# Two attention layers rewritten: fp32r parts, head pairs in row halves, queries in halves

## The diff under test

Queries and keys are cut into two fp32r parts. Three combinations and one padding slot fill 64 rows, so two heads lie in the two row halves of the array; the maxima go into the padding slot. A unit is now two heads and 512 queries, 16 units in all, all pairs of the first half of the queries first. VectorE reduces the tiles of two heads in one instruction; ScalarE takes the exponential of one head at a time, from a ring of three banks; the value products of two key tiles and two heads are issued together into four column groups of one bank, and a product with a constant matrix folds the two key tiles together and turns them back. All transitory score tiles, transposed maxima and outputs share a ring of two slots of two banks. GpSimd's queue issues the loads and the DMA of the maxima.

```diff
-PARTS = 3
-Q_SLOT = [0, 0, 0, 1, 1, 2]
-K_SLOT = [0, 1, 2, 0, 1, 0]
-SLOTS = len(Q_SLOT)
-KS = SLOTS * HD
-KM = KS + PARTS
+PARTS = 2
+PAIRS = HEADS // 2
+SLOTS = 3
+ROW = 64
...
-AHEAD = 3
-EARLY0, EARLY1 = 17, 30
-LEAD = 12
+LEAD = 6
...
+    pt = sb("pt", [P, 4, 2, HALF], F32, A_ + 8 * K)
+
+    q0_t = sb("q0_t", [P, PAIRS, T], F32R, C_)
+    k0_t = sb("k0_t", [P, PAIRS, T], F32R, D_)
+    q1_t = sb("q1_t", [P, PAIRS, T], F32R, C_)
+    k1_t = sb("k1_t", [P, 2, T], F32R, 68 * K)
...
-    units0 = [(op, m, hf) for m in range(2) for op in range(2) for hf in range(2)]
-    split0 = split_parts("qk0", [(parts[2 * m + op], hf) for op, m, hf in units0])
+    units0 = [(1, 0, 0), (1, 1, 0), (1, 0, 1), (1, 1, 1), (0, 0, 0), (0, 1, 0), (0, 0, 1), (0, 1, 1)]
...
+    items0 = [(1, 0, 1, 0, 2), (0, 0, 1, 0, 1), (1, 1, 2, 0, 2), (0, 1, 2, 0, 1), (1, 2, 4, 0, 2), (0, 2, 4, 0, 1),
+              (1, 4, 8, 0, 2), (0, 4, 8, 0, 1), (0, 0, 8, 1, 2)]
...
+    def store_rows(eng, scr, part, rows, cols, op, s_done):
+
+        for dst, src in (((0, 3, 2), 0), ((1, 2, 1), 1)) if op == 0 else (((0, 2, 1), 0), ((2, 3, 1), 1)):
+            n = len(range(*dst))
+            eng.dma_start(scr[rows, dst[0]:dst[1]:dst[2], cols],
+                          part[rows, src:src + 1, cols].bitcast(F32).broadcast_to([rows.stop - rows.start, n, cols.stop - cols.start]))\
+               .then_inc(s_done, 16)
+
+    def load_rows(eng, dst, par, c0, c1, cols, scr, s_done):
+
+        eng.dma_start(dst[ROW * par:ROW * par + ROW, c0:c1, cols],
+                      scr[HD * c0:HD * c1, :, cols].rearrange("(p d) s t -> (d s) p t", d=HD)).then_inc(s_done, 16)
...
+    LOAD0_AT = {-1: (0, 1, 2, 3), 0: (4, 5), 1: (6, 7), 3: (8,)}
...
+    def attention(tag, causal, q_t, k_t, operands, loads, v_ready, extra_pool):
+        shared = k_t.shape[1] == 2
+        units = [(p, qh) for qh in range(2) for p in range(PAIRS)]
...
+        for u, (p, qh) in enumerate(units):
+            for qt in range(4):
+                keys = P * (4 * qh + qt + 1) if causal else T
+                for kh in range(-(-keys // HALF)):
+                    tiles.append((u, qt, kh, min(HALF, keys - HALF * kh)))
             send.append(len(tiles))
...
+        due = [0] * len(tiles)
+        later = NS
+        for i in reversed(range(len(tiles))):
+            due[i] = later = min(tstart[tiles[i][0]] - LEAD, later - 1)
+        ring = [(due[i], 1, "scores", i) for i in range(len(tiles))]
+        rows_at = [due[send[u] - 1] + 2 for u in range(NU)]
+        ring += [(rows_at[u], 2, "rows", u) for u in range(NU)]
+        out_at = [tstart[u + 1] + 3 for u in range(NU)]
+        ring += [(out_at[u], 0, "out", u) for u in range(NU)]
+        ring.sort()
...
+                loads(pool, -1)
+                for v in range(NU):
                     b = v % 2
+                    p, qh = units[v]
                     pool.wait_ge(s_neg, v + 1)
                     if v >= 2:
                         pool.wait_ge(s_nmT, v - 1)
+                    nm = nmd[:, b, :].rearrange("p (m q) -> p m q", m=2)
+                    pool.tensor_copy(nmp[:, b, :, 0, :], nm).then_inc(s_nm, 1)
+                    pool.wait_ge(s_nm, 2 * v + 1)
+                    pool.tensor_tensor(nmp[:, b, :, 1, :], nm, nmp[:, b, :, 0, :].bitcast(F32), ALU.subtract)\
+                        .then_inc(s_nm, 1)
+                    loads(pool, v)
+                    pool.wait_ge(s_nmE, v + 1)
+                    pool.dma_start(q_t[SLOTS:SLOTS + 97:32, p, HALF * qh:HALF * qh + HALF], nmt[:, b, :])\
+                        .then_inc(s_nmR[b], 16)
+                    extra_pool(pool, v)
...
+                def slot_free(n):
+                    if n >= 2:
+                        _, _, kind, i = ring[n - 2]
+                        if kind == "scores":
+                            pe.wait_ge(s_max, i + 1)
+                        elif kind == "rows":
+                            pe.wait_ge(s_nmE, i + 1)
+                        else:
+                            pe.wait_ge(s_at, i + 1)
+
+                def scores(n, i):
+                    u, qt, kh, w = tiles[i]
+                    p, qh = units[u]
                     if i == 0 or tiles[i - 1][0] != u:
+                        operands(pe, u)
+                    slot_free(n)
                     diag = causal and HALF * kh + w == P * (4 * qh + qt + 1)
+                    for par in range(2):
+                        rows = slice(ROW * par, ROW * par + ROW)
+                        m = pe.matmul(PS[:, 2 * (n % 2) + par, 0:w],
+                                      q_t[rows, p, HALF * qh + P * qt:HALF * qh + P * qt + P],
+                                      k_t[rows, keys_of(p), HALF * kh:HALF * kh + w], start=True, stop=not diag)
                     if diag:
+                        for par in range(2):
+                            m = pe.matmul(PS[:, 2 * (n % 2) + par, w - P:w], ident_b[:], mask_b[:, 0, :],
+                                          start=False, stop=True)
                     m.then_inc(s_s, 1)
...
+                def out_tiles(n, u):
+                    p, qh = units[u]
+                    slot_free(n)
+                    pe.wait_ge(s_oE, u + 1)
                     for i in range(4):
+                        rows = slice(0, 64 if causal and qh == 0 and i == 0 else P)
+                        m = pe.matmul(PS[:, 2 * (n % 2), 64 * i:64 * i + 64], o_t[rows, u % 2, P * i:P * i + P],
+                                      fold[rows, :], start=True, stop=True)
                     m.then_inc(s_oT, 1)
...
+                def scores_t(s):
                     u, kt, q0 = steps[s]
+                    p, qh = units[u]
+                    if s == tstart[u]:
+                        pe.wait_ge(s_nmR[u % 2], 16 * (u // 2 + 1))
+                    if s >= 1:
+                        pe.wait_ge(s_e, 2 * s - 1)
+                    for par in range(2):
+                        rows = slice(ROW * par, ROW * par + ROW)
+                        m = pe.matmul(PS[:, 4 + (2 * s + par) % 3, q0:HALF], k_t[rows, keys_of(p), P * kt:P * kt + P],
+                                      q_t[rows, p, HALF * qh + q0:HALF * qh + HALF], start=True,
+                                      stop=not (causal and P * kt >= HALF * qh))
+                    if causal and P * kt >= HALF * qh:
+                        for par in range(2):
+                            m = pe.matmul(PS[:, 4 + (2 * s + par) % 3, q0:q0 + P], ident_b[:], mask_b[:, 1, :],
+                                          start=False, stop=True)
+                    m.then_inc(s_T, 1)
+
+                def pv(g):
+                    u, kt, _ = steps[2 * g]
+                    p, qh = units[u]
+                    pe.wait_ge(s_e, 4 * g + 4)
                     if kt == 0 and u >= 1:
                         pe.wait_ge(s_oE, u)
+                    for odd in range(2):
+                        q0 = steps[2 * g + odd][2]
+                        for par in range(2):
+                            j = 2 * odd + par
+                            w = VW * ((2 * par + p // 4) if shared else (8 * par + p))
+                            m = pe.matmul(PS[32 * j:32 * j + 32, 7, q0:HALF], vaug[:, kt + odd, w:w + 32],
+                                          pt[:, (2 * g + odd) % 4, par, q0:HALF], start=kt == 0,
+                                          stop=s_last(u, kt), skip_group_check=True)
                     m.then_inc(s_pv, 1)
...
+                for s in range(-len(tiles), NS + 4):
+                    if 0 <= s < NS:
+                        scores_t(s)
+                    while n < len(ring) and ring[n][0] <= s:
+                        _, _, kind, i = ring[n]
+                        if kind == "scores":
+                            scores(n, i)
+                        elif kind == "rows":
+                            max_rows(n, i)
+                        else:
+                            out_tiles(n, i)
+                        n += 1
+                    if 2 <= s < NS + 2 and s % 2 == 0:
+                        pv((s - 2) // 2)
...
+                    if 0 <= s < NS:
+                        q0 = steps[s][2]
+                        if s % 2 == 0 and s >= 4:
+                            act.wait_ge(s_pv, (s - 4) // 2 + 1)
+                        act.wait_ge(s_T, s + 1)
+                        for par in range(2):
+                            act.activation(pt[:, s % 4, par, q0:HALF], PS[:, 4 + (2 * s + par) % 3, q0:HALF],
+                                           ACT.Exp, scale=0.25).then_inc(s_e, 1)
...
+                def normalise(n, v):
+                    p, qh = units[v]
                     dve.wait_ge(s_oT, v + 1)
+                    o = PS[:, 2 * (n % 2), 0:256].rearrange("p (t m w) -> p t m w", t=4, w=32)
                     if v >= 2:
                         dve.wait_ge(s_at, v - 1)
                     dve.reciprocal(rden[:, v % 2, :, :], o[:, :, :, HD]).then_inc(s_rd, 1)
```

(166 more changed lines are left out.)

387 lines of the change are left out of this document (100 added, 287 removed).

## The program it belongs to

```python
scores = jnp.einsum('bhqd,bhkd->bhqk', q, k) * SCALE      # first
attn = jax.nn.softmax(scores, axis=-1)
out = jnp.einsum('bhqk,bhkd->bhqd', attn, v)
...
K = jnp.repeat(K, h // g, axis=1)                          # second
scores = jnp.where(causal[None, None], scores, -jnp.inf)
```

## The kernel as it stood

| | us |
|---|---|
| median of 3 runs | 963.96 (963.59 to 964.18) |
| the profiled execution's span | 961.7 |
| TensorE busy in it | 852.2 |
| VectorE busy | 607.0 |
| ScalarE busy | 451.8 |
| GpSimd busy | 310.7 |

### One profiled run, no edit

One profiled execution on the slowest core, in us unless ns is written; L12 is line 12 of the kernel. 1 busy time (PEld: TensorE's weight loads), 2 busy tenths in 40 slices (PEclk: granted clock), 3 DMA queues, 4 the chain that ended last, 5 costly groups with the idle time before them and its releaser, 6 DMA issues.

```text
span 961.7 us, 12240 instructions
## 1 busy us (share of the span) xinstructions
PE 852.2 (89%) x4392; PEld 521.8 (54%) x4392; DVE 607.0 (63%) x1082; ACT 451.8 (47%) x662; POOL 310.7 (32%) x321
## 2 busy tenths in 40 slices
PE   6788999999958999992938999985999999999995
PEld 5512222222237877772823344335788888888884
DVE  6697888888156777767757777706644444444444
ACT  3305666666846565562212564584423333333323
POOL 6001111110023635535300131113135556555632
PEclk9958999999988999996956999997899999999998
DMA  4750040500000200000074010000110110110001
GB/s 133 177 127 4 2 132 2 67 2 1 2 1 1 90 1 1 1 2 0 33 169 161 2 34 3 1 1 2 66 57 10 66 66 1 66 66 1 1 0 44
DMA packets 21420, 38.36 MB, mean 40 GB/s; under 512 B 5200, under 2 KB 15120, under 8 KB 19824
## 3 DMA queue, kind: packets, MB, share of 16 engines
q1 hardware_dynamic: 19488, 20.14, 9.2%
q0 software_dynamic: 1728, 17.37, 4.9%
q10 hardware_dynamic: 144, 0.07, 0.0%
HBM read 30.81 MB, written 6.55 MB: 39 GB/s over the span
## 4 chain that ended last, share of the span: by engine, by line
PE 67%; DVE 19%; ACT 4%; issue 4%; POOL 2%; DMA 2%; SPq 1%; ACTq 0%; DVEq 0%; POOLq 0%
PE PS L520 36%; DVE mx L925 10%; PE PS L819 9%; PE PS L789 8%; PE PS L855 7%; DVE stats L316 1%; DMA ka<-scr_k 1%; DVE f_g L1337 1%; POOL rstd L330 1%; DVE h_lo L1348 1%; PE PS L806 1%; SPq L698 1%; PE PS L420 1%; DVE parts L570 1%; ACT pt L893 1%
## 5 line engine op out<-in xcount | busy, mean ns | idle before, releaser
L925 DVE TENSOR_REDUCE mx<-PS 128x1 f32<-128x512 f32 (+1 forms) x448 | 258.7, 627 | 76.2 <-PE PS L789 54.2
L893 ACT ACTIVATE pt<-PS 128x1024 f32<-128x1024 f32 (+1 forms) x224 | 200.3, 932 | 124.2 <-PE PS L855 76.6
L789 PE MATMUL PS<-ka,qa 96*128 96x512 bf16 (+1 forms) x448 | 159.3, 405 | 26.8 <-DMA ka<-scr_k 16.5
L1791 DVE TENSOR_TENSOR m_glo<-m_g,m_ghi 128x512 fp32r<-128x512 f32 x64 | 82.5, 1290 | 127.7 <-ACT m_ghi L1771 127.7
L855 PE MATMUL PS<-qa,ka 99*128 99x512 bf16 (+1 forms) x448 | 129.0, 366 | 6.4 <-DVE mx L925 5.4
L789 PEld LDWEIGHTS PS<-ka,qa 96*128 96x128 bf16 x448 | 40.8, 103 | 171.2 <-DVE mx L925 138.6
L1807 POOL TENSOR_TENSOR m_sw<-m_s,wb 128x512 f32<-128x512 f32 x64 | 82.7, 1293 | 136.7 <-ACT m_s L1637 112.3
L1637 ACT ACTIVATE m_s<-PS 128x512 f32<-128x512 f32 x64 | 38.3, 598 | 166.2 <-PE PS L520 166.2
L819 PE MATMUL PS<-pt,vaug 128*32 128x512 f32 (+3 forms) x896 | 109.8, 562 | 0.4 <-ACT pt L893 0.4
L762 POOL CAST nmp<-nmd 128x16 bf16<-128x16 f32 x16 | 3.1, 196 | 308.5 <-DVE nmd L931 226.8
L520 PE MATMUL PS<-xhi,w_hi 128*128 128x512 f32 x256 | 100.8, 394 | 0.0
(11 more groups left out here) (242 smaller groups left out, 1412.4 us busy)
## 6 DMA issues: line engine op xcount, KB each, us to landing
stage<-in_w_f POOLq DMA_DIRECT2D x9, 1536.0 KB, 7.2
qa<-scr_q SPq DMA_DIRECT2D x96, 64.0 KB, 3.6
ka<-scr_k SPq DMA_DIRECT2D x30, 128.0 KB, 4.5
scr_q<-parts SPq DMA_DIRECT2D x4, 768.0 KB, 4.7
scr_k<-parts SPq DMA_DIRECT2D x3, 768.0 KB, 3.9
stage<-in_w_a POOLq DMA_DIRECT2D x1, 1088.0 KB, 5.3
x_res<-in_x SPq DMA_DIRECT2D x2, 512.0 KB, 4.8
wraw<-in_w_attn SPq DMA_DIRECT2D x1, 1024.0 KB, 8.0
```

The source lines that it names most:

```text
L789: m = pe.matmul(PS[:, i % s_banks(i), 0:w], qbuf[g % NB][0:KS, qh, hl, P * qt:P * qt + P], kb[0:KS, kx, HALF * kh:HALF * kh + w], start=Tr ...
L893: act.activation(pt[:, pair % 6, :, q0:HALF], PS[:, 2 + 2 * pr:4 + 2 * pr, q0:HALF], ACT.Exp, scale=0.25).then_inc(s_e, 1)
L925: dve.tensor_reduce(mx[:, u % 2, 4 * hl + qt, kh:kh + 1], PS[:, i % s_banks(i), 0:w], AX.X, ALU.max)\
L1791: dve.tensor_tensor(m_glo[:, k % 3, :], m_g[:, k % 2, :], m_ghi[:, k % 3, :].bitcast(F32), ALU.subtract)\
```

## Measured

New time over old: 1.0683, so slower.

The kernel became slower: 1049.43 us median of 4 runs (1027.53 to 1070.91) against 964.07 (963.59 to 965.42). The runs spread with TensorE's mean granted clock, 0.918 and 0.916 in the two shorter ones against 0.869 and 0.874, and the comparison takes the two shorter, 1027.53 and 1032.74, which gives a ratio of 1.0683 with a 95% interval of 1.0651 to 1.0715. The profiled execution spans 1030.9 us, 69.2 more than before.

A forecast was written before the change was run, and what follows sets the result against it. TensorE bound the steady first attention; after, it would drop behind the others at 1.35 us a step. First attention about 186 plus 19, 205 against about 215 us, and 10 to 15 gained in the second: 940 us, range 898 to 988.

The forecast's parts named there:

- TensorE drop behind ScalarE and VectorE: Steady first attention: TensorE, the pacing engine before, would need only 1.0 us per two-head step, less than the others.
- the first attention missed its forecast: First attention: forecast at about 205 us against about 215 before, from 16 x (8 x 1.35 + 0.8) plus 19.
- the sum: First attention: 16 x (8 x 1.35 + 0.8), about 186 us, plus 19 us, giving 205.
- Side by side in the row halves: TensorE's score products: two 64-row products run together, a pair taking one product time, 0.23 us.
- Narrow tiles: Second attention: narrower diagonal tiles should give a gain of 10 to 15 us.
- Handovers: Two-head step, through TensorE's in-order queue: 1.35 us with handovers, 2.7 for four heads against 3.1.
- The extra turn per unit: Sixteen units instead of eight: an extra turn each of maxima, row DMA and output, about 0.7 us; 0.8 in the sum.
- The scratch traffic grows, mostly hidden: Scratch traffic of the kernel: it would grow but stay mostly hidden; no size given.
- The sentence on the other side: Row halves serial, or each unit waits for its row DMA: step 1.6 us or more, end near 985; slower 0.30.
- The 19 us for first tiles, row chain and tail: First attention: 19 us added to the units' 186 us for first tiles, row chain and tail.
- The first step did come earlier, as forecast: Start of the first attention: first maxima need 8 reductions rather than 32, already included in the sum.

## Review

### Why the prediction was wrong

The prediction was 940 us, from 898 to 988, faster; the kernel takes about 1030. The main cause of the slowdown is that a unit of work became dearer in both attentions. Two heads and 512 queries cost 13.55 us against 12.68 in the first; two heads and all queries cost 20.81 against 17.26 in the second; together that is 42 of 69 us. In the first attention runs account for it: with transposes put back in place of the folding product a unit took 13.09 us, with half of the next step's transposed products moved ahead of the value products 12.89, with both, and the rows' DMA on another queue, 12.44. Another 25 us are waits for the small DMA that carries the maxima's rows into the queries, shown by a run in each attention.

The step that failed is the price of a unit. The prediction let TensorE drop behind ScalarE and VectorE, at 1.35 us a step and 0.8 us extra a unit, 11.6 us in all. TensorE did not drop behind: in the second attention it was busy for 24.00 of 24 us at full clock (549.7 to 573.7 us), and in the first it took turns with ScalarE. A step came to 1.475 us and the extra to 1.75, which is 1.95 us a unit and 31 of the 54 us by which the first attention missed its forecast. The rest matches the 23.4 us of waits for the rows, which the sum did not hold. The second attention's gain had no sum: at these prices its two units (four and eight steps) come to 17.8 us, more than the 17.26 of before, so all of it hung on the narrow tiles.

- Side by side in the row halves: right in kind. But a pair of 512 columns takes 0.33 us, not the 0.23 that the sum had; two products one after the other took 0.44 before.
- Narrow tiles, forecast to gain 10 to 15 us in the second attention: it lost 36.5. A pair of 256 columns takes 0.32 us ahead of a mask product, against 0.23 for two products one after the other before. With the mask products left out it took 0.22, so not the width but the masks behind the pair make most of that loss.
- Masks were not in the sum at all. A pair of mask products costs 0.21 us between products in row halves, before 0.12, besides the 0.10 on the pair ahead of it. Left out, they shortened the units by 1.0 to 1.2 us and the second attention by 15.9.
- Handovers: 1.35 us a step was too little; two steps take 2.95. Three banks make TensorE and ScalarE take turns around the value products. With half of the next step's transposed products moved ahead of the value products, and signals per head, two steps took 2.61 us and a unit 0.66 less.
- The extra turn per unit, 0.8 us in the sum, measured 13.55 less four times 2.95, about 1.75. The sum had no row for the folding product in it, which holds TensorE for 1.03 us for two heads where four transposes took 0.44 for four. With transposes put back alone they took 0.59, a unit lost 0.46 us and the kernel about 14.
- "The scratch traffic grows, mostly hidden": wrong. 8 KB of maxima took up to 14.3 us to land behind loads, 1.8 us otherwise. With the rows issued on SyncE's queue 22.7 us of waits stayed in the first attention and the 6.3 of the second went. With the loads held back until the rows had landed, 2.4 us stayed in the first attention, and it took 18.6 us less; the whole time did not fall. The sentence on the other side named this wait, for each unit and within 985 us; it came in four units.
- The 19 us for first tiles, row chain and tail came out as forecast, at 18.9 (259.1 less 16 units and the 23.4 us of waits), but a start partly at half clock and last units of 11.75 and 8.69 us are mixed in it, so this is luck as far as is known. The first step did come earlier, as forecast, at 67.0 us against 74.8.

The sum: 13.9 and 28.4 us for the units; 18.6 and 6.5 for the rows, by the two runs; 1.5 and 1.6 more within the attentions that no run explains; 5.6 behind them, where the clock was at half for longer (from 696.5 to 720.4 and from 730.6 to 751.1 us); less 6.4 between them and 0.5 ahead. That is 69.2. Of the second attention's 28.4 the fold has 7.5 (0.94 us per two units, measured), the masks have an estimated 11, and the remainder was not separated.

### What to carry to other kernels

When a bound engine gets a faster inner product, cost again everything else in its in-order queue per unit: here halving the unit doubled the turns of fold, maxima and rows, and a buffer of one and a half steps turned spare capacity into alternating waits. Products in row halves gained here at 512 columns (0.33 us against 0.44), broke even at 256 (0.22 against 0.23) and lost with a mask product behind them (0.32), so a pair has to be priced together with what follows it. A small DMA that the next unit waits for belongs ahead of bulk loads in time. Another queue helped here where it put the rows ahead of the load (6.3 us in the second attention) and not where the loads had been issued before; and removing the wait did not shorten the whole time; in the profiled execution the clock stayed at half in the next attention.

### What the runs showed of the hardware

- An 8 KB DMA landed 1.8 us after its issue in most units and 9.6 to 14.3 us after it when 1.5 to 3 MB of loads had been issued just before in the first attention. On SyncE's queue, issued at once behind such loads, TensorE had it after 9.6 to 9.7 us. The Trainium skill, "DMA: Bandwidth & Descriptors", section Queues, rings and completion order, offers a mechanism: the completing semaphore write lands only after every earlier write of that DMA engine, across its queues. The runs with the rows on either queue agree, but do not show it apart from the engines simply being busy (the profile's DMA share was 1.0 or above while each of these row DMAs was on its way).
- A pair of 64-row fp32r products takes 0.16, 0.22, 0.28 and 0.33 us at 128, 256, 384 and 512 columns ahead of another pair, by starts in the timelines at full clock; two products one after the other took 0.12, 0.23, 0.33 and 0.44 before. Ahead of a mask product the pairs of 128, 256 and 384 columns take 0.26, 0.32 and mostly 0.37. What in the mask product costs this 0.10 us was not tried.
- With the loads held back, TensorE's clock stayed at 0.50, half of full speed, until 605.4 us, also where it was busy for 24.00 of 24 us (564 to 588; units of 11.3 to 12.3 us instead of 7.38). In the profiled run of the change it rose to full at 549.7 us, 8 us after the first step, and stayed there with the same 24.00 of 24 (549.7 to 573.7). So a recorded busy share does not tell which level will be granted; what decided it here stays open.
